# A selective scan: two of sixteen products with C on GpSimd, the silu limit on VectorE, broadcast rows in one ring

### Which function is being tuned?

```python
def step(h, inp):                
    u_t, d_t, B_t, C_t = inp
    dA = jnp.exp(d_t[..., None] * A)
    h = h * dA + (d_t * u_t)[..., None] * B_t[:, :, None, :]
    y = jnp.einsum('bkdn,bkn->bkd', h, C_t)
    return (h, y)
...
    b, c, h, w = x.shape                   # 4, 128, 48, 48
    L = h * w                              # 2304
    xi = x.transpose(0, 2, 3, 1)
    xn = _layernorm(xi, ln1_g, ln1_b)
    xz = xn @ in_proj_w.T
    xc, z = jnp.split(xz, 2, axis=-1)      # 256 channels each
    xc = xc.transpose(0, 3, 1, 2)
    xc = jax.lax.conv_general_dilated(xc, conv_w, ...) + conv_b[None, :, None, None]
    xc = jax.nn.silu(xc)
    x_hw = xc.reshape(b, DI, L)
    x_wh = xc.transpose(0, 1, 3, 2).reshape(b, DI, L)
    xs = jnp.stack([x_hw, x_wh, x_hw[..., ::-1], x_wh[..., ::-1]], axis=1)
    x_dbl = jnp.einsum('bkdl,kcd->bkcl', xs, x_proj_w)
    dts, Bs, Cs = jnp.split(x_dbl, [R, R + N], axis=2)      # R = 8, N = 16 states
    delta = jax.nn.softplus(jnp.einsum('bkrl,kdr->bkdl', dts, dt_w) + dt_b[None, :, :, None])
    A = -jnp.exp(A_logs)
    out_y = _selective_scan(xs, delta, A, Bs, Cs, Ds)
    ...                                    # sum of the four directions
    y = _layernorm(y, outn_g, outn_b)
    y = y * jax.nn.silu(z)
    out = xi + y @ out_proj_w.T
...
x = _L0_conv_ref(x, ...)                   # the layer that the change touches
x = _L1_conv_ref(x, ...)                   # deformable convolution
t = _to_tokens(x)
t = t + _L2_attn_ref(_ln_t(t), ...)
t = t + _L2_ffn_ref(_ln_t(t), ...)
t = t + _L3_attn_ref(_ln_t(t), ...)
t = t + _L3_ffn_ref(_ln_t(t), ...)
x = _from_tokens(t, x)
```

### What does the change do?

In the states 1 and 4 of every unit (`POOLED`) the product with C is done by GpSimd (`cmul`), in place on H, with the row of C broadcast from DRAM like those of B; 160 of the 1280 products are then GpSimd's, and their `c_spread` is gone. The `add` of such a step is put one step later in TensorE's list, ahead of the next `c_spread`. Two steps after such a step the scan is issued as two instructions, one for each half, the half whose factors lie outside the middle bank first. The limit in silu (add 1, min 1e18; 80 instructions) goes from GpSimd to VectorE. The rows of B and C are loaded one by one into a ring of six rows, in the order in which GpSimd uses them, where before there were three buffers of two rows; the store to DRAM takes 32 rows where it took 16.

```diff
--- before.py
+++ after.py
@@ -113,6 +113,7 @@
     ph = Phase(nc, "a")
     S, upto = ph.sem, ph.upto
     N, CS, BP = 16, 480, 256
+    POOLED = (1, 4)
     CHUNK = [(c * CS, min(CS, L - c * CS)) for c in range(5)]
     ident = K["ident"]
     sz_dram = nc.dram_tensor("a_sz", (B, 128, 2, L), F32, kind="Internal").ap()
@@ -146,8 +147,8 @@
     du = ph.sb("du", [128, 2, 2, CS])
     stk = ph.sb("stk", [96, 2, CS], BF16)
     fb = ph.sb("fb", [105, CS])
-    NB, ND, NH, AHEAD = 3, 4, 4, 3
-    Bs = ph.sb("Bs", [128, NB, 2, CS])
+    NR, ND, NH, AHEAD = 6, 4, 4, 3
+    rows = ph.sb("rows", [128, NR, CS])
     dBu = ph.sb("dBu", [128, ND, 2 * CS + 2])
     H = ph.sb("H", [128, NH, 2 * CS + 2])
     sq = ph.sb("sq", [128, 2, BP])
@@ -159,7 +160,7 @@
 
     zb = zt[:, :, 0:CS]
     t1, szi = (zt[:, j, :].rearrange("p (j c) -> p j c", j=2) for j in range(2))
-    b_rows = nc.dram_tensor("a_brows", (80, N, CS), F32, kind="Internal").ap()
+    b_rows = nc.dram_tensor("a_brows", (80, 2 * N, CS), F32, kind="Internal").ap()
 
     pA = ph.ps("pA", [128, 3, 512])
     pC = ph.ps("pC", [128, 512])
@@ -199,9 +200,14 @@
         t = t[:, 0:2 * size(g) + 2]
         return t[:, ::-1] if units[g // N][2] else t
 
-    def factors(g):
+    def factors(g, turned=True):
         at = 512 * (g % 2 + 1) - size(g) - 1
-        return span(pAf[:, at:at + 2 * size(g) + 2], g)
+        t = pAf[:, at:at + 2 * size(g) + 2]
+        return span(t, g) if turned else t
+
+    def part(t, g, h):
+        t = t[:, h * (size(g) + 1):(h + 1) * (size(g) + 1)]
+        return t[:, ::-1] if units[g // N][2] else t
 
     def inner(t, g):
         low = 0 if units[g // N][2] else 1
@@ -409,6 +415,40 @@
         if 0 <= g < G:
             ph.put(kind, g)
 
+    def pooled(g):
+        return 0 <= g < G and g % N in POOLED
+
+    def last_spread(g):
+        while pooled(g):
+            g -= 1
+        return g
+
+    def weigh(g):
+        if pooled(g):
+            ph.put("cmul", g)
+        else:
+            put_at("hc", g)
+
+    def spread_c(g):
+        if not pooled(g):
+            put_at("c_spread", g)
+
+    def users(g):
+        return ([("cmul", g - 1)] if pooled(g - 1) else []) + ([("dbu", g + AHEAD)] if g + AHEAD < G else [])
+
+    row_users = [("dbu", g) for g in range(AHEAD)] + [user for g in range(G + 1) for user in users(g)]
+    loaded = [0]
+
+    def load_rows(done):
+        while loaded[0] < min(done + NR, len(row_users)):
+            kind, g = row_users[loaded[0]]
+            while ("b_store", (g // N,)) not in ph.rank:
+                crowded[0] = False
+                next(nxt)
+                further()
+            ph.put("row_load", loaded[0])
+            loaded[0] += 1
+
     def ready_for(u):
 
         b, o, d, ck = units[u]
@@ -418,15 +458,13 @@
     drain(first_maps())
     lent = {k: signals for signals, k in banks if k > 1}
     banks[:] = [(signals, k) for signals, k in banks if k < 2]
-    for p in range(NB):
-        ph.put("b_load", p)
+    todo, nxt, used = [rest_of_front()], iter(()), 0
+    load_rows(0)
     ph.put("exp", 0)
     for g in range(AHEAD):
         ph.put("dbu", g)
-        if g % 2:
-            ph.put("b_load", g // 2 + NB)
-    todo = [rest_of_front()]
-    nxt = iter(())
+        used += 1
+        load_rows(used)
     for g in range(G):
         u, n = divmod(g, N)
         if n == 0:
@@ -439,22 +477,19 @@
         ph.put("scan", g)
         put_at("exp", g + 1)
         ph.put("carry", g)
-        put_at("c_spread", g - 1)
-        put_at("add", g - 2)
-        put_at("hc", g - 1)
+        if pooled(g - 3):
+            ph.put("add", g - 3)
+        spread_c(g - 1)
+        if not pooled(g - 2):
+            put_at("add", g - 2)
+        weigh(g - 1)
         put_at("dbu", g + AHEAD)
         if n == 1 and u:
             ph.put("y_out", u - 1)
         if n in (8, 10):
             ph.put("inject", u, n // 10)
-        if (g + AHEAD) % 2:
-            p = (g + AHEAD) // 2 + NB
-            if p < G // 2:
-                while ("b_store", (2 * p // N,)) not in ph.rank:
-                    crowded[0] = False
-                    next(nxt)
-                    further()
-                ph.put("b_load", p)
+        used += len(users(g))
+        load_rows(used)
         crowded[0] = n in (8, 10)
         next(nxt, None)
         while n == N - AHEAD - 1 and next(nxt, "end") != "end":
@@ -463,9 +498,9 @@
         for k in range(6 if u == 0 and not ready_for(1) else 4 if not ready_for(4) else 2 if u < 4 or UB <= u and u % UB < 5 and n % 2 else 1):
             crowded[0] = crowded[0] and ready_for(1) and k != (1 if ready_for(4) else 2)
             further()
-    ph.put("c_spread", G - 1)
+    spread_c(G - 1)
     ph.put("add", G - 2)
-    ph.put("hc", G - 1)
+    weigh(G - 1)
     ph.put("add", G - 1)
     ph.put("y_out", NU - 1)
     while todo:
@@ -523,16 +558,18 @@
                     u = key[0]
                     z = CHUNK[units[u][3]][1]
                     sy.wait_ge(S("dts"), u + 1)
-                    sy.dma_start(b_rows[u, :, 0:z], fb[0:N, 0:z]).then_inc(S("b_stored"), 16)
-                elif kind == "b_load":
-                    p = key[0]
-                    u, n = divmod(2 * p, N)
+                    sy.dma_start(b_rows[u, :, 0:z], fb[0:2 * N, 0:z]).then_inc(S("b_stored"), 16)
+                elif kind == "row_load":
+                    i = key[0]
+                    what, g = row_users[i]
+                    u, n = divmod(g, N)
+                    z = size(g)
                     sy.wait_ge(S("b_stored"), 16 * (u + 1))
-                    if p >= NB:
-                        sy.wait_ge(S("dbu"), 2 * (p - NB) + 2)
-                    z = size(2 * p)
-                    sy.dma_start(Bs[:, p % NB, :, 0:z], b_rows[u, n:n + 2, 0:z].unsqueeze(0).broadcast_to([128, 2, z])
-                                 ).then_inc(S(f"b_loaded{p % NB}"), 16)
+                    if i >= NR:
+                        before, g0 = row_users[i - NR]
+                        sy.wait_ge(S(before), upto(before, g0))
+                    sy.dma_start(rows[:, i % NR, 0:z], b_rows[u, n + (N if what == "cmul" else 0), 0:z].unsqueeze(0)
+                                 .broadcast_to([128, z])).then_inc(S(f"row_loaded{i % NR}"), 16)
 
         @block.tensor
         def _(pe):
@@ -647,7 +684,7 @@
                     if n == 0:
                         pe.wait_ge(S("px_low"), u + 1)
                     if g:
-                        pe.wait_ge(S("hc"), g)
+                        pe.wait_ge(S("hc"), upto("hc", last_spread(g - 1)))
                     else:
                         wait_lent(pe, 5)
                     mm(pC[:, 0:size(g)], sel[:, 16 + n:17 + n].broadcast_to([96, 128]), stk[:, u % 2, 0:size(g)]
@@ -660,7 +697,10 @@
                     if g == 0:
                         wait_lent(pe, 6)
                         wait_lent(pe, 7)
-                    pe.wait_ge(S("hc"), g + 1)
+                    if pooled(g):
+                        pe.wait_ge(S("cmul"), upto("cmul", g))
+                    else:
+                        pe.wait_ge(S("hc"), upto("hc", g))
                     for h in range(2):
                         m = mm(pY[:, h, 0:size(g)], ident, inner(H[:, g % NH, :], g)[:, h, :], n == 0, n == N - 1)
                     m.then_inc(S(kind), 1)
@@ -718,6 +758,10 @@
                     k = 5 * b + c
                     v.wait_ge(S("f_rstd"), k + 1)
                     v.tensor_tensor(rs[:, 0:z], taken("f_centre", key)[:, 0:z], rs[:, 0:z], ALU.mult).then_inc(S(kind), 1)
+                elif kind == "si_min":
+                    out = silu_buf(*key)
+                    v.wait_ge(S("si_exp"), upto("si_exp", *key))
+                    v.tensor_scalar(out, out, 1.0, 1e18, ALU.add, ALU.min).then_inc(S(kind), 1)
                 elif kind == "si_out":
                     what, b, h, c = key
                     z = CHUNK[c][1]
@@ -744,15 +788,25 @@
                     g = key[0]
                     v.wait_ge(S("dbu"), g + 1)
                     v.wait_ge(S("joined"), g + 1)
-                    v.wait_ge(S("exp"), 2 * g + 2)
                     if g >= NH:
                         v.wait_ge(S("add"), g - NH + 1)
-                    v.tensor_tensor_scan(span(H[:, g % NH, :], g), factors(g), span(dBu[:, g % ND, :], g),
-                                         0.0, ALU.mult, ALU.add).then_inc(S(kind), 1)
+                    if pooled(g - 2):
+                        first = g % 2
+                        v.wait_ge(S("exp"), 2 * g + 1)
+                        v.tensor_tensor_scan(part(H[:, g % NH, :], g, first), part(factors(g, False), g, first),
+                                             part(dBu[:, g % ND, :], g, first), 0.0, ALU.mult, ALU.add)
+                        v.wait_ge(S("exp"), 2 * g + 2)
+                        v.tensor_tensor_scan(part(H[:, g % NH, :], g, 1 - first), part(factors(g, False), g, 1 - first),
```

(30 more changed lines are left out.)

### What does the profiler show before the change?

The page is one execution under the profiler, slowest core; times in us unless marked ns, Lnnn a source line. Parts: engine busy times, 40 slices in busy tenths (PEclk is TensorE's granted clock), DMA queues, the critical chain, the costliest instruction groups (busy, mean ns, idle before and its releaser), DMA issues. The chain is left out here.

```text
span 10567.7 us, 163898 instructions
## 1 busy us (share of the span) xinstructions
PE 8965.1 (85%) x58878; PEld 4647.6 (44%) x58878; DVE 7550.1 (71%) x8522; ACT 6061.9 (57%) x12480; POOL 5837.3 (55%) x3881
## 2 busy tenths in 40 slices
PE   7888888888898877677788998988989998799997
PEld 3333333333333333466555555555555554433334
DVE  5999999999999999677666666555665664354442
ACT  4666666666666666222366666666666666333333
POOL 5888889988988888577533332322332331034441
PEclk9999999999999999899989999999999999889998
DMA  2222222222222222577400000000000000300004
GB/s 73 77 79 73 81 79 79 77 80 80 79 77 81 77 77 82 162 234 228 145 1 1 5 5 1 5 1 4 1 5 1 5 2 11 139 1 1 1 1 148
DMA packets 259098, 623.58 MB, mean 59 GB/s; under 512 B 26279, under 2 KB 114447, under 8 KB 255992
## 3 DMA queue, kind: packets, MB, share of 16 engines
q1 hardware_dynamic: 203672, 438.27, 12.7%
q0 software_dynamic: 51840, 169.91, 5.3%
q10 hardware_dynamic: 2784, 4.92, 0.1%
HBM read 572.09 MB, written 40.90 MB: 58 GB/s over the span
## 5 line engine op out<-in xcount | busy, mean ns | idle before, releaser
L978 POOL TENSOR_TENSOR a_dBu<-a_du,a_Bs 128x960 f32<-128x960 f32 (+1 forms) x1280 | 2714.5, 2144 | 224.1 <-DVE a_H L750 203.9
L750 DVE TENSOR_TENSOR_SCAN a_H<-a_pA,a_dBu 128x962 f32<-128x962 f32 (+1 forms) x1280 | 2655.6, 2075 | 107.0 <-ACT a_pA L919 55.0
L919 ACT ACTIVATE a_pA<-a_delta,a_al 128x480 f32<-128x480 f32 (+1 forms) x2560 | 1624.9, 639 | 1148.4 <-DVE a_H L750 1143.5
L541 PE MATMUL a_pY<-a_H,cst 128*128 128x480 f32 (+1 forms) x5120 | 2211.6, 554 | 34.0 <-ACT a_Y L936 33.5
L758 DVE TENSOR_TENSOR a_H<-a_H,a_pC 128x960 f32<-128x960 f32 (+1 forms) x1280 | 1396.9, 1091 | 82.5 <-PE a_pC L541 81.3
L541 PEld LDWEIGHTS a_pY<-a_H,cst 128*128 128x128 f32 x5120 | 975.4, 193 | 703.8 <-issue 538.5
L3433 POOL TENSOR_TENSOR e_P<-e_P 128x1024 f32<-128x1024 f32 (+1 forms) x240 | 454.6, 1919 | 955.4 <-ACT e_P L3404 950.9
L541 PE MATMUL a_pC<-a_stk,a_sel 96*128 96x480 bf16 (+1 forms) x1280 | 470.9, 368 | 514.1 <-DVE a_H L758 505.7
L2459 POOL TENSOR_TENSOR c_KF<-c_KF,c_dg 128x1056 f32<-128x1056 f32 x192 | 386.4, 2013 | 668.9 <-DVE c_MX L2219 668.5
L1089 POOL DMA_INDIRECT b_gath<-b_tab,b_idx x648 | 613.6, 947 | 249.9 <-issue 191.9
L3305 DVE TENSOR_REDUCE e_part<-e_slot 128x2 f32<-128x1024 f32 (+3 forms) x400 | 418.6, 1069 | 428.3 <-PE e_slot L3154 426.5
(11 more groups left out here) (481 smaller groups left out, 17519.0 us busy)
## 6 DMA issues: line engine op xcount, KB each, us to landing
a_Bs<-a_brows SPq DMA_DIRECT2D x512, 480.0 KB, 3.6
a_Bs<-a_brows SPq DMA_DIRECT2D x128, 384.0 KB, 3.5
d_W<-in_d_w SPq DMA_DIRECT2D x32, 1024.0 KB, 8.7
f_W<-in_f_w SPq DMA_DIRECT2D x32, 1024.0 KB, 8.4
b_tab<-b_TT SPq DMA_DIRECT2D x32, 576.0 KB, 12.2
b_gath<-b_tab,b_idx POOLq DMA_INDIRECT x648, 3.7
a_zt<-a_sz SPq DMA_DIRECT2D x36, 256.0 KB, 3.3
a_sz<-a_zt SPq DMA_DIRECT2D x16, 480.0 KB, 4.9
```

The costliest lines, as they stand in the source:

```text
L541: return pe.matmul(out, lhsT, rhs, start=start, stop=stop, skip_group_check=True)
L750: v.tensor_tensor_scan(span(H[:, g % NH, :], g), factors(g), span(dBu[:, g % ND, :], g), 0.0, ALU.mult, ALU.add).then_inc(S(kind), 1)
L919: s.activation(pA[:, k, at:at + z], delta[:, u % 2, h, 0:z], ACT.Exp, scale=al[:, o + 2 * d, h, n:n + 1]).then_inc(S(kind), 1)
L978: g.tensor_tensor(inner(dBu[:, i % ND, :], i), du[:, u % 2, :, 0:z], Bs[:, p % NB, i % 2, 0:z].unsqueeze(1).broadcast_to([128, 2, z]), ALU ...
```

### How fast was the old version?

| | us |
|---|---|
| time before, median of 3 | 10582.22 (10574.18 to 10584.03) |
| the profiled execution, its time | 10569.52 |
| the profiled execution, its span | 10567.7 |
| VectorE busy: scan (L750) / product with C (L758) | 2655.6 / 1396.9 |
| GpSimd busy: delta·u·B (L978) | 2714.5 |
| TensorE busy on pY from H (L541) | 2211.6 |
| ScalarE busy: factors (L919) | 1624.9 |

### Did it help?

The edit hardly moved the run time (+0.20%).

The changed kernel takes 10600.73 us (median of 26 runs, 10576.09 to 10612.63) against 10579.29 us for the kernel before (median of 26): ratio 1.0020, 95% interval 1.0014 to 1.0026. It is slower by about 21 us, where 85 us faster were forecast. The profiled execution took 10599.36 us; its scans run from 78.32 to 4294.55 us, before from 79.29 to 4257.28, so in the profiled executions the stage is 38 us longer; what lies behind it took 6,310 us before and 6,303 after, with no edit there.

The account below looks back on a forecast made before the run. VectorE was taken to bound the scan stage and to lose 160 - 32 - 13 = 115 us, with 30 us of new waits for GpSimd: 10,582 - 115 + 30 = 10,497 us, range 10,455 to 10,560.

Parts of the forecast that it names:

- The pooled products by themselves: Scan stage: 160 of 1,280 products with C leave VectorE, about 160 us; split scans cost 13, new waits 30.
- VectorE bounds the stage, and what leaves it shortens it.: Scan stage, about 4,260 us: VectorE 96% busy, loses 115 us; the stage shortens if GpSimd keeps pace.
- The new waits are for GpSimd, 30 us, since it is then level with VectorE.: Scan stage: GpSimd at 3.07 us a step, VectorE 3.08; bursts of delta work no longer all hidden, 30 us.
- The late add falls into TensorE's idle time.: TensorE's list in the scan stage: the add put later fills idle time; no cost in the sum.
- The split scan hides the factors of the middle bank: 160 split scans on VectorE: they hide the middle bank's factors; second instruction 0.08 us each, 13 us.
- A silu limit takes 0.4 us on VectorE, 32 us in all.: 80 silu limits come to VectorE in the scan stage, an estimated 0.4 us each, 32 us.
- The rival named in the forecast: Scan stage: GpSimd becomes the bound, 1 us more wait behind each of 160 products, about 10,627 us; slower 0.08.

### Why was the prediction wrong?

The prediction was 10,497 us, with a chance of 83% for faster; measured were 10,601 against 10,579 us, slower by 0.2%. The main cause is that the time taken off VectorE came back as waits: in the scan stage its work fell by 86 us and its waits rose by 124 us (from 214 to 338), 69 of them for TensorE's spread of C and 39 for ScalarE's factors.

The miss, from 85 us faster to 21 slower, splits over three steps of the sum. The pooled products by themselves were to bring 117 us (160 saved, less 13 for the split scans and 30 of waits); with the silu limit on GpSimd and the add in its old place the kernel took 10,542 us, 35 us less than before: 82 us of the miss. The late add (the add of a pooled step, one step later in TensorE's list) was put at nothing and cost 31 us beside those products, 38 with the silu limit on VectorE as well. The silu limit was put at 32 us and cost 25 in the changed kernel, 7 less. Together 82 + 31 - 7 = 106 us. With the late add alone undone the kernel took 10,556 us, with the silu limit alone back on GpSimd 10,567 us: either repair brings the kernel to or below the time before, and neither brings the forecast.

- "VectorE bounds the stage, and what leaves it shortens it." This is the step that failed, and the largest. The work left as forecast: products with C fell by 175 us and the split scans added 15, a gain of 160 us where 147 were forecast. A share of 96% busy said that VectorE was the limit with its products in between; it did not say that TensorE and ScalarE would be ready 1.04 us sooner. With the late add and the silu limit undone VectorE's work was 154 us less than before and its waits 131 us more, 52 for the spread and 74 for the factors. That they come because one bank for the spread, one shared bank for the factors and the order of the lists tie the two engines to VectorE, so that a missing product lets two scans follow each other, is read from the lists and the traces; no run gave the factors or the spread another bank.
- "The new waits are for GpSimd, 30 us, since it is then level with VectorE." The scan did not wait longer for GpSimd: 38.6 us before, 33.3 after, 45 with the silu limit back on GpSimd. Yet GpSimd's added work does reach VectorE, through TensorE, whose matmuls wait for GpSimd's products and hold up the spread behind them. TensorE waited 19 us for GpSimd before, 29 in the changed kernel, and 106 with the late add and the silu limit undone; in 15 units of that kernel VectorE's wait behind such a matmul is 2.1 to 3.3 us where it was 0.7 to 1.5. The forecast looked for these waits in one place only.
- "The late add falls into TensorE's idle time." It is the reverse: it takes work out of a place where TensorE then sits idle, and puts it ahead of a spread that VectorE waits for. In one unit of the trace TensorE idled 2.16 us there, its granted clock over the two stretches of 3 us that hold this idle time and what follows was 0.68 and 0.75 instead of 1.00, the matmuls then took 2.08 and 2.42 us instead of 1.13 and 1.78, and VectorE waited 3.08 us. In 24 of 26 such places the clock fell, and without the late add at none of them. With the add back in its place the kernel was 38 us faster, VectorE's wait there fell from 79 to 4 us in 70 of the 80 units, and the clock in the middle of the stage was 0.99 instead of 0.97 and 0.98. How much of the 38 us is the clock and how much the mere order was not separated. Putting the add behind the spread of the same late step was no cure: 10,684 us, because a later scan waits for that add's buffer, 53 us in all where the changed kernel waits under 1.
- "The split scan hides the factors of the middle bank" (the scan two steps after a pooled one is issued in halves, so that it can start on one). In part. The split scans still waited 65 us for the factors, most of it at the scan of state 3 (53 us in 70 units, 17 before), where ScalarE's list also holds the copy-out of the last unit's sum and the first copies of the next projection. This did not change when the add was put back (50 us). No run left the split out, so what it saves is not known.
- "A silu limit takes 0.4 us on VectorE, 32 us in all." The 0.4 us was an estimate with no run behind it, and it is right for the undisturbed instruction (0.40 us; 0.35 in the short chunks). The eighty took 81 us. Of them 51 were stretched, and each of these ended 0.21 to 0.27 us after the end of a GpSimd instruction, so GpSimd's work is what held them up. The kernel paid less than that: the move cost 25 us (give or take 12) with the pooled products beside it, which leave VectorE idle time, and 18 us (give or take 20) with the add in its place as well. Alone, without pooled products, it cost 57 us (give or take 21; 10,620 against 10,569). That the stretching would vanish in another form of the instruction was not tried.
- The rival named in the forecast, GpSimd becoming the bound with 1 us of new waits of the scan for each of its products, 10,627 us, came nearer to the measured time by a mechanism that did not happen: that is luck.
- The ring of single rows was left out of the sum, rightly: alone it took 10,569 us, ratio 0.9993 with an interval that includes 1.

Of the two pooled states, state 4 is worth having and state 1, with the late add, is not: pooled alone, with the silu limit on GpSimd, they took 10,545 and 10,589 us. State 1 stands where the copy-out of a unit's sum, the next projection and a norm's matmuls crowd the lists. Even with the add in its place, both states together (10,542 us) are no better than state 4 alone by more than the noise.

### What carries over to other kernels?

An instruction taken off the busiest engine is worth its time only where the engines that feed the next instruction can be ready that much sooner: before adding it up, look at one period of the timeline and ask what each operand of the next instruction would be waiting for. Delaying an instruction in an in-order list moves two things, the work it delays and the hole it leaves, and here the hole went with a lower clock of TensorE as well. An engine that is relieved can also be held up at second hand, by an engine that waits for the one that took the work over. An instruction moved onto VectorE with both ends in SBUF is to be timed with GpSimd running beside it, as it will run, and then by the kernel's time: 81 us of such instructions cost 25 us here.

### What did the runs show of the hardware?

A VectorE instruction that adds one constant, takes the minimum with another and has both ends in SBUF (the silu limit, 128x384 and 128x480, f32) took 0.35 to 0.41 us with GpSimd out of the way and up to 6.39 us with it at work. In the changed kernel 51 of the 80 were stretched, and all 51 ended 0.21 to 0.27 us after the end of a GpSimd instruction; 49 got in at the first such end, two did not. VectorE's timeline at the longest:

```profile
2050.86 6.39 DVE L764 TENSOR_SCALAR a_zt<-a_zt 128x384 f32<-128x384 f32 x1
```

and GpSimd's beside it:

```profile
2046.11 6.58 POOL L1028 TENSOR_TENSOR a_dBu<-a_du,a_rows 128x960 f32<-128x960 f32 x3
2052.64 2.21 POOL L1037 TENSOR_TENSOR a_H<-a_H,a_rows 128x960 f32<-128x960 f32 x1
2054.81 2.22 POOL L1028 TENSOR_TENSOR a_dBu<-a_du,a_rows 128x960 f32<-128x960 f32 x1
```

The limit ended at 2057.25, 0.22 us after GpSimd's last product, which ended at 2057.03. Two boundaries between GpSimd's instructions, at 2052.6 and 2054.8, passed without letting it in. The scan and the product with C, which each read one operand from PSUM, kept their times beside the same GpSimd work (2152 and 1131 ns). The Trainium skill, page "SBUF — State Buffer", section "Who interferes with whom", says that a `tensor_scalar` can run in a mode that uses the port pair shared with GpSimd, and that whichever engine comes first holds the pair for its whole instruction while the other is fully blocked. The trace agrees on the blocking, 6.39 us against 0.35 for this size; that the block can outlast a GpSimd instruction is this case's finding, seen twice in 51 (6.39 and 5.37 us). Which mode the instruction ran in no trace here shows.

A gap of some 2 us in TensorE's work in the midst of a dense stage went with a granted clock of 0.68 and 0.75 over the two stretches of 3 us from 2321 to 2327 us, where before a gap of 1.40 us at the same place left it at 1.00. Over the middle of the stage the clock was 0.99 before, 0.97 to 0.98 after, and 0.95 to 0.96 with the late add behind the spread. A late add did not lower it everywhere: with only state 4 pooled it stayed at 0.98 to 1.00 over the stage.

VectorE's time does not follow its work when other engines hand over to it in each step: 154 us of work less went with 131 us of waits more, in the kernel with the late add and the silu limit undone.
